# Decay products of half the tiles moved to GpSimd, the second evacuation copy to ScalarE, short unread products into the mixer's second bank

## The chip, the core and the metric

The kernel runs on one core of one Trainium2 chip. The metric is the device time of one execution in microseconds. Its engines go by the names of the profile: PE is TensorE, DVE is VectorE, ACT is ScalarE, POOL is GpSimd, SP is SyncE. Each works through its own queue in order; they meet only through semaphores.

## What is computed

One decoder layer, batch 8, sequence 256, width 128, all in float32: a state-space mixer, cross attention with 16 heads, and a mixture of 8 experts of which each token takes two; a layer norm follows each of the three. Cut to what matters here:

```python
# mixer (B_SZ, L = 8, 256; 4 heads of 64; the kernel uses chunks of one tile of 128 positions)
Lmat = jnp.exp(_segsum(a))                       # decays, lower triangle
scores = jnp.einsum('bcln,bcsn->bcls', Ck, Bk)
M = scores[:, None] * Lmat                       # the decay products
Yd = jnp.einsum('bhcls,bcshp->bclhp', M, Xc)
y = ((Yd + Yo) + xh * D) * jax.nn.silu(z)
x = layernorm(x + (x + rms(y) @ W_out))          # x1
# cross attention
atten = jax.nn.softmax(jnp.einsum('bqhd,bkhd->bhqk', q, k) / jnp.sqrt(8), axis=3)
out = jnp.einsum('bhqk,bkhv->bqhv', atten, v).reshape(b, s, d) @ Wo.T + bo
x = layernorm(x + out)                           # x2
# experts: the two best of 8 per token, silu(x w0) * (x w1), then wo, weighed and summed
```

## The kernel before

**Stages.** A front (0 to some 48 us) loads, normalises and projects. A long middle follows, one list of stages (`middle_order`, line 249) that every engine walks through in the same order, each doing the stages that it has a function for. After it come the expert tiles (39 of 128 rows, about 270 to 393 us) and the last norm.

**Units.** The mixer works on 16 tiles `t` of 128 positions, two per batch. The attention works on 64 pairs of heads, eight per batch. The middle runs over steps `n` from -43 to 63. Step `n` holds the scores, exponentials and weighing of pair `n`, and, 13 pairs ahead (`LEAD`), the scores and row maxima of pair `n + 13`; the maxima are needed ahead of the exponentials of their batch. So the first maxima are those of step -13.

**The attention's loop.** In `scores` PE writes eight small products, four into the bank pair of the exponentials and four into that of the maxima, but waits first for the previous reduction (`nmax`) and the previous exponentials (`probs`). DVE's `maxima` reduces a bank pair to four columns in one instruction (line 1203). ACT's `exps` takes the exponential of the other pair (line 1513). From step 33 on the maxima alternate between two bank pairs. PE's `weigh` multiplies the probabilities with the values into the bank `AV` (line 900), and after each two of four groups a half of the sums is complete: `evacuate(b, 0)` (step 8b+5) and `evacuate(b, 1)` (step 8b+9) copy it to `avT`, before on ACT (line 1521) and DVE (line 1211). PE may only write the next group into `AV` once the copy is done (`av_lo`, `av_hi`). `divide`, `turn_heads`, `out_project`, `x2_norm` (line 1241), `split_x2`, `gate_top` and `rank_chosen` of the batch follow in later steps, and POOL's `place_chosen` sends its rows out with four indirect DMAs (line 1698).

**The mixer inside the steps.** Tile `t` has its `mix_matrix` in step `tile_step(t)`; for tiles 8 to 15 that is -8, -4, 0, 4, 8, 12, 16, 20. Around it stand, in steps relative to that one: POOL's scaling of the inputs (-5) and subtraction of the running sums (`mask_decays`, -3, line 1623), ACT's `mix_exps` (-1, lines 1465 and 1468) that makes the decays, DVE's `mix_matrix` (0, line 1145) that multiplies the decays of the four heads with the tile's scores, 128 x 512 elements, and PE's `mix` (+3, line 799) that needs the product, after which DVE sums and POOL gates `y` (line 1645). Of every even tile PE also computes a state in `mix_matrix` (line 781), in the bank `MIX`, and ACT copies it out (line 1477). The normalised x1 of a batch (`mix_norm`, line 1188) follows nine steps after the product of its second tile: for batches 3 to 6 in steps -3, 5, 13 and 21.

**Bank `MIX`.** The mixer's small products on PE share it one after the other (state, turned y, projection, turned x1, query). PE's helper `mix_bank.wait()` waits until the last reader of that bank has finished.

**Unread products.** `unread_step` and `unread` issue products of a constant whose result nobody reads.

Of the kernel before, what the change touches and what calls it, by code (L numbers as in the profile page):

```python
# [13 lines left out]
ACT = mybir.ActivationFunctionType  # L14
ALU = mybir.AluOpType
AX_X = mybir.AxisListType.X

P = 128
B = 8
S = 256  # L20
D = 128
NT = B * S // P
TPS = S // P
DI = 256
NS = 32
NH = 4
# [7 lines left out]
GR = AH // GJ  # L34
# [8 lines left out]
BANK = 512  # L43
# [30 lines left out]
SPLIT_LAG, ROWS_LAG = 0, 3  # L74
COLUMN_HALVES = (slice(0, P // 2), slice(P // 2, P))
# [189 lines left out]
def middle_order():  # L265

    piece = 0
    for n in range(FIRST_STEP, NPAIR):
# [30 lines left out]
        if UNREAD_FROM <= n < 4 and n != 2 or n >= ALL_MAXIMA - 1:  # L299
            yield "unread_step", n  # L300
        elif n % PAIRS_B == GR - 1:
            yield "unread_step", n
    for h, half_tile in enumerate(expert_halves()):
        yield from END_HALVES.get(h, ())
        if 0 <= h - CLEAR_FROM < NE:
            yield "clear_rows", h - CLEAR_FROM
        yield from half_tile
# [27 lines left out]
def build(nc, A, out):  # L335
    ctx = ExitStack()
    with ctx:
# [340 lines left out]
        def tensor_program():  # L678
# [86 lines left out]

            def score_tiles():
                q.wait_ge(s["bcT"], NT // GROUP)
                for t in range(NT):
                    at, g = in_group(t)
                    m = TE.matmul(bank(t % GROUP)[:, g * P:(g + 1) * P], bcT[at, g, 0, :], bcT[at, g, 1, :],  # L770
                                  start=True, stop=True, tile_position=(at.start, 0))
                m.then_inc(s["score_mm"], 1)
# [275 lines left out]
            middle = dict(unread_step=unread_step, mix_matrix=mix_matrix, mix=mix, turn_mixed=turn_mixed, mix_project=mix_project,  # L1048
# [10 lines left out]
        def vector_program():  # L1059
# [79 lines left out]
            def mix_matrix(t):  # L1139
                if t == TURNED_SUMS:  # L1140
                    q.wait_ge(s["fall"], TURNED_SUMS)
                    V.memset(AV, 0.0).then_inc(s["steps_v"], 1)
                q.wait_ge(s["score"], GROUP)
                q.wait_ge(s["decay"], t + 1)
                V.tensor_tensor(decay[:, t % 3], decay[:, t % 3], scores[:, t, :].unsqueeze(1).to_broadcast([P, NH, P]),  # L1145
                                ALU.mult).then_inc(s["mat"], 1)
# [58 lines left out]

            def evacuate(b, half):
                if half:
                    q.wait_ge(s["av_mm"], GR * (b + 1))
                    q.wait_ge(s["heads_t"], TPS * b)
                    q.wait_ge(a["init_dram"], INIT)  # L1210
                    V.tensor_copy(avT[:, BANK:], AV).then_inc(s["av_hi"], 1)
# [154 lines left out]
            for stage, *at in front_order():  # L1366
                if stage in front:
                    front[stage](*at)
            middle = dict(mix_matrix=mix_matrix, mix=mix, mix_residual=mix_residual, mix_norm=mix_norm,
                          query=query, maxima=maxima, evacuate=evacuate,  # L1370
# [31 lines left out]
        def scalar_program():  # L1402
# [113 lines left out]
            def evacuate(b, half):  # L1516
                if half == 0:
                    q.wait_ge(s["av_mm"], GR * b + GR // 2)
                    q.wait_ge(s["heads_t"], TPS * b)
                    q.wait_ge(a["init_dram"], INIT)  # L1520
                    C.activation(avT[:, 0:BANK], AV, ACT.Identity).then_inc(s["av_lo"], 1)
# [77 lines left out]
        def pool_program():  # L1599
# [17 lines left out]
            def mask_decays(t):  # L1617
                if t < TURNED_SUMS:
                    return
                wide = cs_wide[:, t % 4]  # L1620
                q.wait_ge(a[f"cs{t % 4}"], 16 * len(range(t % 4, t + 1, 4)) - 16 * (t % 4 < TURNED_SUMS))
                q.wait_ge(s["steps_a"], DEC_SET)
                G.tensor_tensor(wide, wide, cs[:, t, :].unsqueeze(2).to_broadcast([P, NH, P]), ALU.subtract).then_inc(s["diff"], 1)

# [115 lines left out]
            middle = dict(mask_decays=mask_decays, scale_inputs=scale_inputs, mix=mix, turn_mixed=turn_mixed,  # L1740
# [83 lines left out]
```

## Time and profile before

| | us |
|---|---|
| median of 3 runs | 420.87 |
| lowest, highest | 419.69, 422.19 |
| the profiled execution | 419.4 |
| its span | 418.0 |

| engine | busy us of the span | share |
|---|---|---|
| PE | 347.5 | 83% |
| DVE | 292.7 | 70% |
| ACT | 235.1 | 56% |
| POOL | 230.0 | 55% |

The profile is that of one execution. Times in its views count from the start of the span. A timeline lists instructions in order of time, with start, duration, engine, line, operation, output and input, and in brackets how long the engine sat idle before it and on what. The granted clock is the share of full speed (2.4 GHz) that TensorE was allowed; at half it runs at 1.2 GHz. An average over the whole span hides that its stages have different limits, so the views are read stage by stage.

### The profile page before, as it was taken

The numbers are of one execution on the slowest core, as the hardware profiler recorded it, in microseconds if no ns is written. First come the engines' busy times: TensorE is split into PE (matmuls) and PEld (weight loads), VectorE is DVE, ScalarE is ACT, GpSimd is POOL, SyncE is SP. The second block draws the span as 40 slices with busy tenths as digits, with TensorE's granted clock in tenths as the row PEclk, the third lists the DMA queues.
The fourth block names the chain that finished last, engine by engine and source line by source line (L and its number), as shares of the span: only waits on it lengthen the run. The fifth ranks groups of instructions, "written<-read, shape, count | busy, mean of one in ns | idle before, by whom it ended". The sixth has DMA issues, their size and how long they took to land.

```text
span 418.0 us, 8987 instructions
## 1 busy us (share of the span) xinstructions
PE 347.5 (83%) x2849; PEld 238.1 (57%) x2849; DVE 292.7 (70%) x836; ACT 235.1 (56%) x460; POOL 230.0 (55%) x341
## 2 busy tenths in 40 slices
PE   1999977888877879898878899988997999999900
PEld 1666645555434445454444445467876998998800
DVE  3555645888788897878796737386775777777737
ACT  2677544432667565455577677734634656656513
POOL 2660598845444444271569788546574455455525
PEclk9999999999999998989999999999998999999955
DMA  8933322626515040322624353211112211111054
GB/s 267 333 109 107 93 76 69 203 83 192 165 31 165 5 139 5 92 73 77 194 68 124 119 159 100 70 33 39 52 41 82 72 41 52 51 42 45 29 168 150
DMA packets 44461, 41.97 MB, mean 100 GB/s; under 512 B 4560, under 2 KB 38416, under 8 KB 44416
## 3 DMA queue, kind: packets, MB, share of 16 engines
q1 hardware_dynamic: 41136, 35.10, 28.6%
q0 software_dynamic: 2272, 4.69, 3.1%
q10 hardware_dynamic: 1008, 1.61, 1.1%
q8 instruction: 25, 0.41, 0.5%
q14 instruction: 20, 0.16, 0.1%
HBM read 26.36 MB, written 14.75 MB: 98 GB/s over the span
## 4 chain that ended last, share of the span: by engine, by line
PE 56%; DVE 21%; issue 7%; POOL 7%; ACT 4%; DMA 2%; another core or an unknown queue 2%; ACTq 0%; DVEq 0%; POOLq 0%
PE banks L1010 12%; DVE nm L1203 8%; PE banks L1037 6%; PE banks L1025 4%; PE banks L695 4%; PE banks L852 4%; PE banks L900 3%; PE banks L1038 2%; PE banks L752 2%; DVE ctx_in L1145 2%; PE banks L930 2%; PE banks L799 2%; PE banks L843 1%; PE banks L760 1%
## 5 line engine op out<-in xcount | busy, mean ns | idle before, releaser
L1203 DVE TENSOR_REDUCE nm<-banks 128x4 f32<-128x1024 f32 x64 | 78.0, 1219 | 17.8 <-PE banks L843 13.4
L1513 ACT ACTIVATE probs_all<-banks 128x1024 f32<-128x1024 f32 x64 | 65.4, 1022 | 37.3 <-PE banks L852 30.5
L1010 PE MATMUL banks<-w_split,scores_in 128*128 x234 | 65.2, 413 | 0.0
L852 PE MATMUL banks<-scores_in 32*128 32x256 f32 x256 | 32.8, 331 | 19.8 <-DVE nm L1203 12.3
L1010 PEld LDWEIGHTS banks<-w_split,scores_in 128*128 128x128 f32 x234 | 41.3, 191 | 7.9 <-issue 1.1
L1335 DVE TENSOR_TENSOR ctx_in<-ctx_in,banks 128x512 f32<-128x512 f32 x39 | 26.8, 687 | 26.5 <-ACT ctx_in L1560 22.7
L1698 POOL DMA_INDIRECT slots_dram<-rows,place_u x32 | 31.8, 995 | 23.6 <-DVE count L1295 16.1
L1720 POOL DMA_INDIRECT y_dram<-x,scatter_u x39 | 38.4, 984 | 11.4 <-POOL x L1716 9.5
L852 PEld LDWEIGHTS banks<-scores_in 32*128 32x128 f32 x256 | 19.9, 186 | 42.9 <-DVE nm L1203 21.4
L1560 ACT ACTIVATE ctx_in<-banks 128x512 f32<-128x512 f32 x39 | 23.3, 599 | 35.8 <-PE banks L1010 35.0
L1037 PE MATMUL banks<-w_split,scores_in 128*128 x156 | 39.6, 331 | 2.9 <-ACT scores_in L1566 2.2
L900 PE MATMUL banks<-probs_all,vals 128*9 128x256 f32 x512 | 40.4, 388 | 0.2
L1716 POOL TENSOR_TENSOR x<-x,scores_in 128x128 f32<-128x128 f32 x36 | 15.4, 429 | 35.9 <-DVE x L1356 35.8
L1038 PE MATMUL banks<-w_split,scores_in 128*128 x156 | 35.1, 225 | 0.0
L843 PE MATMUL banks<-scores_in 32*128 32x256 f32 x256 | 32.8, 333 | 2.5 <-DVE nm L1203 2.1
L1037 PEld LDWEIGHTS banks<-w_split,scores_in 128*128 128x128 f32 x156 | 29.7, 191 | 5.6 <-issue 4.1
L1710 POOL TENSOR_TENSOR w_split<-ctx_in,w_split 128x512 fp32r<-128x512 f32 x24 | 30.0, 1270 | 5.1 <-ACT w_split L1546 5.1
L1038 PEld LDWEIGHTS banks<-w_split,scores_in 128*128 128x128 f32 x156 | 30.2, 193 | 1.3
L1341 DVE TENSOR_TENSOR scores_in<-banks,scores_in 128x512 fp32r<-128x512 f32 x39 | 26.7, 685 | 2.4 <-ACT scores_in L1566 2.4
L1645 POOL TENSOR_TENSOR y<-y,proj 128x256 f32<-128x256 f32 x16 | 13.7, 854 | 21.4 <-DVE y L1167 21.4
L1566 ACT ACTIVATE scores_in<-banks 128x512 fp32r<-128x512 f32 x39 | 23.4, 599 | 2.9 <-PE banks L1025 1.4
L1572 ACT ACTIVATE x<-banks,scores_in 128x128 f32<-128x128 f32 x39 | 14.3, 368 | 18.8 <-PE banks L1038 15.2
(228 smaller groups left out, 805.9 us busy)
## 6 DMA issues: line engine op xcount, KB each, us to landing
scores_in<-k_dram SPq DMA_DIRECT2D x32, 128.0 KB, 2.7
scores_in<-q_dram SPq DMA_DIRECT2D x32, 128.0 KB, 2.7
ctx_in<-in_L_ffn_w SPq DMA_DIRECT2D x16, 256.0 KB, 2.9
cs_wide<-cs_dram SPq DMA_DIRECT2D x14, 256.0 KB, 3.6
scores_in<-slots_dram SPq DMA_DIRECT2D x39, 65.0 KB, 1.9
k_dram<-split_qk SPq DMA_DIRECT2D x8, 256.0 KB, 2.5
q_dram<-split_qk SPq DMA_DIRECT2D x8, 256.0 KB, 2.3
ctx_in<-in_L_ffn_wo SPq DMA_DIRECT2D x8, 256.0 KB, 3.2
```

Source lines behind the costliest of these rows:

```text
L843: return TE.matmul(maxima_of(n)[:, i * BANK + k * S:i * BANK + (k + 1) * S], queries[rows_j, ring, r, k * P:(k + 1) * P], keys[rows_j, rin ...
L852: return TE.matmul(EXPS[:, i * BANK + k * S:i * BANK + (k + 1) * S], keys[rows_j, ring, r, k * P:(k + 1) * P], queries[rows_j, ring, r, :] ...
L900: m = TE.matmul(AV[32 * j:32 * j + HD + 1, r % 2 * S:(r % 2 + 1) * S], vals[:, TPS * b + k, GR * j + r, :], probs(2 * quad + j // 2)[:, j ...
L1010: m = TE.matmul(up_bank(i, j), xT[:, i % XT, xh, :], all_weights[:, c + j * FF:][:, bass.ds(expert_at[i], FF)], start=n == 0, stop=n == 2)
L1037: TE.matmul(yb[:, 0:2 * D], hsT[:, slot, 0, c * P:(c + 1) * P], w, start=c == 0, stop=False)
L1038: m = TE.matmul(yb[:, 0:D], hsT[:, slot, 1, c * P:(c + 1) * P], all_weights[:, W_OUT + 2 * c * D:][:, bass.ds(expert_at[i], D)], start=Fal ...
L1203: V.tensor_reduce(most, maxima_of(n).rearrange("p (j k q) -> p j k q", j=2, k=TPS), AX_X, ALU.max, negate=True).then_inc(s["nmax"], 1)
L1335: V.tensor_tensor(hid[:, slot, :], sil[:, slot, :], up_bank(i, 1), ALU.mult).then_inc(s["hid"], 1)
L1513: C.activation(probs(n).rearrange("p j k q -> p (j k q)"), EXPS, ACT.Exp, scale=SCALE).then_inc(s["probs"], 1)
L1698: G.indirect_dma_start(slots_dram[:, :], bass.IndirectOffsetOnAxis(ap=place_u[:, b % 2, i:i + 1], axis=0), rows[:, b % 2, i // TPS, i % TP ...
L1710: G.tensor_tensor(rest, raw, head.bitcast(F32), ALU.subtract).then_inc(s["w_lo"], 1)
L1720: G.indirect_dma_start(y_dram[:, :], bass.IndirectOffsetOnAxis(ap=scatter_u[:, i:i + 1], axis=0), y, None).then_inc(a[f"y_out{i % Y_RING}" ...
```

## The change

Three edits. POOL does `mix_matrix` for tiles 8 to 15, in the place in the list where DVE did it; DVE keeps tiles 0 to 7. ACT does both halves of `evacuate`, and DVE none. At the end of nine steps PE issues one more unread product, of 256 (`S`) or 128 (`P`) columns, into `MIX`, after waiting for that bank's last reader.

```diff
+UNREAD_IN_MIX = {1: S, 4: S, 5: P, 8: S, 9: P, 13: S, 16: S, 17: P, 24: S}
+MATRIX_BY_POOL = 8
...
             yield "unread_step", n
+        if n in UNREAD_IN_MIX:
+            yield "unread_in_mix", UNREAD_IN_MIX[n]
...
+            def unread_in_mix(width):
+                mix_bank.wait()
+                TE.matmul(MIX[:, 0:width], ident, kv[:, 0:width], start=True, stop=True)
...
                 if t == TURNED_SUMS:
                     q.wait_ge(s["fall"], TURNED_SUMS)
                     V.memset(AV, 0.0).then_inc(s["steps_v"], 1)
+                if t >= MATRIX_BY_POOL:
+                    return
                 q.wait_ge(s["score"], GROUP)
...
-            def evacuate(b, half):
-                if half:
-                    q.wait_ge(s["av_mm"], GR * (b + 1))
-                    q.wait_ge(s["heads_t"], TPS * b)
-                    q.wait_ge(a["init_dram"], INIT)
-                    V.tensor_copy(avT[:, BANK:], AV).then_inc(s["av_hi"], 1)
...
             def evacuate(b, half):
-                if half == 0:
-                    q.wait_ge(s["av_mm"], GR * b + GR // 2)
-                    q.wait_ge(s["heads_t"], TPS * b)
-                    q.wait_ge(a["init_dram"], INIT)
-                    C.activation(avT[:, 0:BANK], AV, ACT.Identity).then_inc(s["av_lo"], 1)
+                q.wait_ge(s["av_mm"], GR * b + (half + 1) * GR // 2)
+                q.wait_ge(s["heads_t"], TPS * b)
+                q.wait_ge(a["init_dram"], INIT)
+                C.activation(avT[:, half * BANK:(half + 1) * BANK], AV, ACT.Identity).then_inc(s["av_hi" if half else "av_lo"], 1)
...
+            def mix_matrix(t):
+                if t < MATRIX_BY_POOL:
+                    return
+                q.wait_ge(s["score"], GROUP)
+                q.wait_ge(s["decay"], t + 1)
+                G.tensor_tensor(decay[:, t % 3], decay[:, t % 3], scores[:, t, :].unsqueeze(1).to_broadcast([P, NH, P]),
+                                ALU.mult).then_inc(s["mat"], 1)
```

## Rows read from the trace of the kernel before

**Rows 1.** The page: the span, and the chain that ended last by engine.
```profile
span 418.0 us, 8987 instructions
...
PE 56%; DVE 21%; issue 7%; POOL 7%; ACT 4%; DMA 2%; another core or an unknown queue 2%; ACTq 0%; DVEq 0%; POOLq 0%
```
**Rows 2.** Timeline of DVE, steps 1 and 2: start, us, operation [idle before].
```profile
110.21 1.23 DVE L1203 TENSOR_REDUCE nm<-banks 128x4 f32<-128x1024 f32 x1
112.08 1.23 DVE L1203 TENSOR_REDUCE nm<-banks 128x4 f32<-128x1024 f32 x1 [0.64 <-PE banks L843]
```
**Rows 3.** Timeline of DVE, steps 12 and 13, 16 and 17, 20 and 21.
```profile
137.83 1.23 DVE L1203 TENSOR_REDUCE nm<-banks 128x4 f32<-128x1024 f32 x1 [0.33 <-PE banks L843]
...
140.51 1.21 DVE L1203 TENSOR_REDUCE nm<-banks 128x4 f32<-128x1024 f32 x1
...
149.35 1.22 DVE L1203 TENSOR_REDUCE nm<-banks 128x4 f32<-128x1024 f32 x1
...
151.38 1.54 DVE L1145 TENSOR_TENSOR ctx_in<-ctx_in,scores 128x512 f32<-128x512 f32 x1
152.85 1.21 DVE L1203 TENSOR_REDUCE nm<-banks 128x4 f32<-128x1024 f32 x1
...
162.61 1.23 DVE L1203 TENSOR_REDUCE nm<-banks 128x4 f32<-128x1024 f32 x1 [0.33 <-PE banks L843]
...
164.83 1.22 DVE L1203 TENSOR_REDUCE nm<-banks 128x4 f32<-128x1024 f32 x1
```
**Rows 4.** Two lines by themselves, product and subtraction: ns least/median/most, first and last start.
```profile
L1145 DVE TENSOR_TENSOR ctx_in<-ctx_in,scores x16: 674/872/1540, 49.3 to 164.2; 128x512 f32<-128x512 f32 x16
L1623 POOL TENSOR_TENSOR cs_wide<-cs_wide,cs x14: 1032/1035/1042, 52.7 to 151.3; 128x512 f32<-128x512 f32 x14
```
**Rows 5.** Timeline of DVE, the writes of x1 in steps 5 and 13.
```profile
120.58 1.64 DVE L1188 TENSOR_SCALAR x<-r,mv,rs 128x128 f32<-128x128 f32 x2
...
141.65 0.75 DVE L1188 TENSOR_SCALAR x<-r,mv,rs 128x128 f32<-128x128 f32 x2
```
**Rows 6.** Timeline of PE at the end of step 17.
```profile
152.57 0.38 PE L940 MATMUL banks<-first,x_in 128*128 128x128 f32 x2
154.11 0.38 PE L852 MATMUL banks<-scores_in 32*128 32x256 f32 x1 [1.16 <-DVE nm L1203]
```
**Rows 7.** Stretches: PE, PEld, DVE, ACT, POOL busy, granted clock, DMA, GB/s.
```profile
156.00:158.00 2.00, 1.91 (x17) 1.29 (x20) 1.61 (x8) 1.63 (x3) 1.67 (x6) 0.57 0.00 0
```
**Rows 8.** Timeline of PE, first product of the scores of steps 11, 12, 19, 20.
```profile
132.90 0.35 PE L852 MATMUL banks<-scores_in 32*128 32x256 f32 x1 [0.27 <-DVE nm L1203]
...
137.24 0.38 PE L852 MATMUL banks<-scores_in 32*128 32x256 f32 x1
...
156.18 0.46 PE L852 MATMUL banks<-scores_in 32*128 32x256 f32 x1
...
162.02 0.38 PE L852 MATMUL banks<-scores_in 32*128 32x256 f32 x1
```
**Rows 9.** ACT: timeline of steps 17 and 18, and its copy's line by itself.
```profile
153.27 0.62 ACT L1534 ACTIVATE rows<-x_in 128x512 f32<-128x512 f32 x1
...
154.66 1.02 ACT L1513 ACTIVATE probs_all<-banks 128x1024 f32<-128x1024 f32 x1 [0.38 <-PE banks L852]
...
L1521 ACT ACTIVATE avT<-banks x8: 572/573/603, 120.5 to 263.4; 128x512 f32<-128x512 f32 x8
```
**Rows 10.** Timelines of POOL and ACT, first and fifth batch placed: fourth DMA, ACT's restart.
```profile
180.59 0.96 POOL L1698 DMA_INDIRECT slots_dram<-rows,place_u  x1 [0.30 <-issue]
...
182.32 0.60 ACT L1489 ACTIVATE first<-banks 128x512 f32<-128x512 f32 x1 [1.86 <-PE banks L810]
...
256.62 0.97 POOL L1698 DMA_INDIRECT slots_dram<-rows,place_u  x1 [0.30 <-issue]
...
258.36 1.02 ACT L1513 ACTIVATE probs_all<-banks 128x1024 f32<-128x1024 f32 x1 [1.30 <-PE banks L852]
```
**Rows 11.** The chain that ended last, the last batch's second copy.
```profile
272.55 0.69 DVE avT L1211
```

More of the change, by code:

```diff
@@ L1047, in tensor_program @@
                     front[stage](*at)
-            middle = dict(unread_step=unread_step, mix_matrix=mix_matrix, mix=mix, turn_mixed=turn_mixed, mix_project=mix_project,
+            middle = dict(unread_step=unread_step, unread_in_mix=unread_in_mix, mix_matrix=mix_matrix, mix=mix, turn_mixed=turn_mixed, mix_project=mix_project,
                           turn_x1=turn_x1, query=query, scores=scores, maxima_out=maxima_out, weigh=weigh,
@@ L1369, in vector_program @@
             middle = dict(mix_matrix=mix_matrix, mix=mix, mix_residual=mix_residual, mix_norm=mix_norm,
-                          query=query, maxima=maxima, evacuate=evacuate,
+                          query=query, maxima=maxima,
                           divide=divide, out_project=out_project, x2_norm=x2_norm, gate_top=gate_top, choose=choose,
@@ L1739, in pool_program @@
                 G.tensor_scalar(w_out[:, c, :], w_out[:, c, :], rms_w[:, c:c + 1], 0.5 * float(np.sqrt(DI)), ALU.mult, ALU.mult).then_inc(s["consts_g"], 1)
-            middle = dict(mask_decays=mask_decays, scale_inputs=scale_inputs, mix=mix, turn_mixed=turn_mixed,
+            middle = dict(mask_decays=mask_decays, mix_matrix=mix_matrix, scale_inputs=scale_inputs, mix=mix, turn_mixed=turn_mixed,
                           mix_residual=mix_residual, out_project=out_project, split_maxima=split_maxima, choose=choose, place_chosen=place_chosen,
```

## The prediction

> **What bounds the kernel now.** I read the chain of waits first. PE holds 56% of it and DVE 21% [rows 1], so DVE work counts only where the two engines wait for each other. That is the attention loop, some 76 to 237 us into the span. One of its steps is: PE writes the scores of two heads, DVE reduces them to maxima, and only then may PE write the next scores into the same bank (two banks are in use only from step 33 on). The timeline of DVE shows the floor of such a step: two reductions start 1.87 us apart, and DVE is idle for 0.64 of it, waiting for PE [rows 2]. So DVE has 0.64 us per step for other work, and only what goes beyond costs time. Steps are called n below, as in the code; tile t of the mixer has its product at step 4(t-10), so tiles 8 to 15 stand at steps -8, -4, ... 20.
>
> **The products leave DVE.** The product on DVE takes 0.67 us when it is alone and 0.87 in the median [rows 4]; against 0.64 of free time it costs 0.03 to 0.23 where nothing else is in the step. Tiles 8 to 12 are such cases: 0 to 1.15 together; I take 0.4, because their steps are mostly held by PE's own queue. The last three share their step with other work, and there the distance of two reductions less 1.87 is the price. Tile 13: 137.83 to 140.51, 2.68, so 0.81 too long. Tile 14: 149.35 to 152.85, 3.50; the reduction could start where the product does, at 151.38, so 1.47 is on offer. Tile 15: 162.61 to 164.83, 2.22, so 0.35 [rows 3].
>
> **They arrive on POOL.** The nearest row is POOL's subtraction on the same shape, also with a broadcast operand: 1.035 us [rows 4]. I take 1.03; eight of them are 8.2 us on an engine that is idle for long stretches of this stage. POOL's queue now waits there for ScalarE's decay of the tile; behind it stands the subtraction for the next tile, for which ScalarE waits a step and a half later, and then POOL's gating of y at step 4(t-10)+3. PE needs the product only at that step too, three floor steps (5.6 us) after, against two POOL instructions of 1.03. So it is covered; were the cover gone, each would cost up to 1.03.
> What is not covered is contention. DVE's normalisation of x1 comes one step after tiles 9, 11 and 13 (steps -3, 5 and 13), as a pair of writes: 0.75 us with little beside it, 1.64 beside POOL's work [rows 5]. Now POOL has product and subtraction back to back there. Bounds for a pair: no change, or both writes wait for a whole POOL instruction, 0.75 + 2 x 1.03 = 2.8. I take about 1.6 (the row of the pair that already lies beside POOL): the pair of step 13 loses 0.85, step -3 loses 0.3, step 5 nothing. That eats tiles 8 to 13: 0.4 + 0.81 - 0.85 - 0.3, about **0**. Ends: a gain of 1.2 (nothing given back) or a loss of 3.6, worked out below.
>
> **The second half of the weighed sums goes to ScalarE.** The copy takes 0.573 us there [rows 9] instead of 0.69 on DVE [rows 11]. It now stands behind split_x2 in ScalarE's queue and in front of the next exponentials; PE's next weighing waits for it, and so does all that PE has queued behind that. At step 17 this bites. PE's transposition of x2 ends at 152.57 + 0.38, a short unread product (below) follows it, and the next scores start at 153.25 instead of 154.11 [rows 6], 0.86 of tile 14's 1.47. But ScalarE copies the rows until 153.89 [rows 9], then the halves until 154.4, then the square of the mixer (before, it lay between 153.89 and 154.66, so 0.77 at most; I take 0.5), so the exponentials start at 154.85, where before they started at 154.66 [rows 9], and end at 155.87. The scores of step 19 wait for them: 155.9 instead of 156.18 [rows 8]. So tile 14 brings **0.3** of 1.47.
> At steps 25, 33, 41, 49 and 57 (batches 2 to 6) the copy's 0.57 is hidden by another wait. POOL there issues four indirect DMAs, and ScalarE starts again 0.77 us after the fourth has ended: 180.59 + 0.96 = 181.55 and 182.32 at the first batch, 256.62 + 0.97 = 257.59 and 258.36 at the fifth [rows 10]; the three batches between are alike. Scores that come 0.57 later still come before that. The cost is 0 to 0.57 per batch; I take 0. For the last batch DVE's copy lies on the chain [rows 11]; behind it come the ranks of the last but two batches. Without it 0 to 0.69 is gained, and ScalarE's transposed hidden rows come 0.5 later; I take **0.4**.
>
> **The nine unread products.** One of 256 columns keeps PE some 0.5 us, one of 128 some 0.3 (estimates from the transposition of 2 x 128 columns, 0.38 [rows 6]). Most stand in front of scores that wait for a reduction, and there cost nothing. Two wait for the mixer's bank behind ScalarE's state (steps 8 and 16); they end just ahead of the reduction. Cost 0 to 0.3 each, in the terms above where it counts.
> Their worth lies in the clock. Steps 11 and 19 have the same list of work on PE. Step 11 takes 137.24 - 132.90 = 4.34 us, step 19 162.02 - 156.18 = 5.84 [rows 8], and in 156 to 158 the granted clock is 0.57, so for most of it the lower of the two levels, 1.2 GHz [rows 7]. It fell after two idle gaps of PE of 1.16 us, of which [rows 6] has the second. The unread products of steps 16 and 17 stand in these gaps, and the second gap is closed by the product's leaving too. I take it that the clock stays up: **1.5**. A second fall, 177 to 180, lies inside the wait for POOL [rows 10] and is worth 0.
>
> **Sum.** 0 + 0.3 + 1.5 + 0.35 + 0.4 = 2.55 us; nothing behind step 20 is seen to take it back, since the loading of weights starts at step 36 and runs relative to the steps. The profiled execution took 419.4 us (418.0 of span [rows 1] and 1.4 around it), 1.5 below the median of 420.87. So 416.9 for an execution like the profiled one, and 420.87 - 2.5 = **418.4** for the median, 0.6% less. What a measurement can tell here is about 0.5%, 2.1 us: below 418.8 is faster, above 423.0 slower.
>
> **The rivals.**
> *The clock falls all the same*, in step 19 or in another step that PE bounds. For it: gaps of like length elsewhere in the loop come without a fall, so the gap alone doesn't decide, and PE still waits for ScalarE at step 18. Then 1.0 is left: 419.9.
> *Nothing is given back and the median gains more than the profile*: the norm pairs stay as they are (1.2 more), and the median run, 1.5 slower than the profiled one, loses a fall more. Half of both: 417.0.
> *The norm pairs are locked out* by POOL: each of six writes waits for a whole POOL instruction. A pair then takes 2.8 instead of 1.64 (step 5) and 0.75 (step 13), for step -3 the mean of the two: 1.2 + 2.0 + 1.6 = 4.8 lost, 1.2 won by tiles 8 to 13, so 3.6 worse than my sum: 422.0, **slower than before**. It decides from the point where the three pairs together lose more than 1.2 + 2.5. Against it: at 120.58 POOL was busy throughout, and the pair took 1.64, not 2.8 [rows 5]. The Trainium skill says this on its page "SBUF — State Buffer", "Who interferes with whom": GpSimd shares one pair of ports with VectorE, an instruction of VectorE with two SBUF inputs, or in a two-port mode, competes for it, and the second to issue blocks until the first has finished. By that rule the pairs wait fully; the longer pair of [rows 5] agrees with it in direction, and a sum by it is this rival's.
> *ScalarE's copy is not hidden* in batches 2 to 6: 5 x 0.57 = 2.85 on top, 421.3. For it: from step 33 on the scores often wait for exponentials. Against it: [rows 10].
>
> **How the numbers follow.** Forecast 0.47 (its own range 417.4 to 419.4), clock 0.18, more gain 0.17, locked pairs 0.09, copy not hidden 0.09. Faster by over 0.5% takes six tenths of the forecast, nearly all of the third and some 0.03 of the clock case: 0.48. Slower needs two of the bad cases together (422.0 + 1.5 is 423.5): 0.07. The rest, 0.45, is within. The range goes from 415.9, a full 1.2 and 1.3 below the forecast, to 421.5, which leaves out half of the locked pairs.
>
> **What would show it.** In the profile after: POOL's product at 1.03 to 1.1; reductions 1.87 apart after the half divisions of steps 12 and 20; norm pairs of 1.6, not 2.8; no granted clock below 1 around step 19, and that step at 4.3 us; ScalarE's second copy between rows and square, with the exponentials of step 18 right behind; the restart 0.77 after the fourth indirect DMA unchanged. I am wrong if steps 25 to 27 grow by 0.5 each batch, if the clock falls elsewhere in the loop, or if the gain up to step 24 is gone by the first expert tile.

## The result: slower by 0.9%

The changed kernel takes 424.73 us in the median of 30 runs (420.25 to 430.83), the kernel before 419.94 in the median of 30 runs beside it (417.71 to 431.41). The ratio is 1.0094, 95% interval [1.0071, 1.0117]. In a later round, beside its parts, it was 1.0067 [1.0031, 1.0102]. Ratios and intervals leave out each kernel's executions that took over 1.5% longer than its fastest, while the medians are over all, so a ratio is not the quotient of the two medians (1.1% apart here). The forecast was 418.4 with a range up to 421.5, so the time lies outside the range, on the other side.

**The profile after.** The page: span, busy time by engine, and the chain that ended last by engine.

```profile
span 427.4 us, 9010 instructions
...
PE 361.4 (85%) x2867; PEld 246.0 (58%) x2867; DVE 284.3 (67%) x820; ACT 238.2 (56%) x468; POOL 236.9 (55%) x349
...
PE 62%; DVE 17%; issue 7%; ACT 5%; DMA 3%; POOL 3%; another core or an unknown queue 1%; SPq 0%; ACTq 0%; DVEq 0%; POOLq 0%
```

Beside [rows 1], DVE lost 8.4 us of work (292.7 to 284.3) and its share of the chain fell from 21% to 17%, as the change means it to. But PE's busy time rose by 13.9 us, far more than nine short products can cost, and PE's share of the chain rose from 56% to 62%. PE does the same work more slowly, and that is the granted clock. This profiled execution took 428.86 us at a mean granted clock of 0.943 (0.965 in the profile before), and one fall of the clock in it, at 78 us, even lies ahead of the first edited step. So the steps below are read from a second profile of the same kernel (`e13_after_again`: 423.41 us, span 422.1, clock 0.957).

Where the time goes, from the distances of two of DVE's reductions (start to start, us). The last column is the kernel of this study with the lowest median (`e9_halves_last_copy`), to which the text comes at the end.

| steps | what stands there | before | changed | lowest |
|---|---|---|---|---|
| -4 | tile 9's product | 2.15 | 1.82 | 1.82 |
| -3 | writes of x1, batch 3 | 2.38 | 3.22 | 2.37 |
| 4 and 8 | tiles 11 and 12 | 3.87 | 3.73 | 3.73 |
| 5 | writes of x1, batch 4 | 2.70 | 2.62 | 2.07 |
| 12 | tile 13 | 2.68 | 1.87 | 1.87 |
| 13 | writes of x1, batch 5 | 1.86 | 3.16 | 2.30 |
| 15 | scores, bound by PE | 5.12 | 6.69 | 5.12 |
| 16 to 18 | tile 14, copy | 7.65 | 9.71 | 6.60 |
| 19 | scores, bound by PE | 5.61 | 4.34 | 4.34 |
| 20 | tile 15 | 2.22 | 1.87 | 1.87 |
| 25 and 26 | copy, POOL's four DMAs | 5.86 | 5.93 | 5.86 |

The products' steps came out as forecast: steps 12 and 20 at the floor of 1.87 [rows 2, 3], and tiles 9, 11 and 12 gave 0.47. The loss stands in the steps of the writes of x1 (+0.84, -0.08, +1.30) and in steps 15 to 18 (+3.63). In the first profile steps -2 and -1 are 3.04 longer as well (1.91 and 3.41 became 2.40 and 5.96).

**The writes of x1.** Timeline of DVE in the second profile of the changed kernel, the pairs of steps -3, 5 and 13 (start, us, of both writes together):

```profile
101.92 2.16 DVE L1198 TENSOR_SCALAR x<-r,mv,rs 128x128 f32<-128x128 f32 x2
...
121.46 1.56 DVE L1198 TENSOR_SCALAR x<-r,mv,rs 128x128 f32<-128x128 f32 x2
...
141.60 2.10 DVE L1198 TENSOR_SCALAR x<-r,mv,rs 128x128 f32<-128x128 f32 x2
```

And POOL at the same times:

```profile
101.73 1.26 POOL L1632 TENSOR_TENSOR ctx_in<-ctx_in,scores 128x512 f32<-128x512 f32 x1
102.96 1.04 POOL L1625 TENSOR_TENSOR cs_wide<-cs_wide,cs 128x512 f32<-128x512 f32 x1
...
121.62 1.32 POOL L1632 TENSOR_TENSOR ctx_in<-ctx_in,scores 128x512 f32<-128x512 f32 x1
122.90 1.03 POOL L1625 TENSOR_TENSOR cs_wide<-cs_wide,cs 128x512 f32<-128x512 f32 x1
...
141.33 1.28 POOL L1632 TENSOR_TENSOR ctx_in<-ctx_in,scores 128x512 f32<-128x512 f32 x1
142.57 1.04 POOL L1625 TENSOR_TENSOR cs_wide<-cs_wide,cs 128x512 f32<-128x512 f32 x1
```

Lay the ends side by side. In step -3 the subtraction ends at 102.96 + 1.04 = 104.00 and the pair at 104.08. In step 13 they end at 143.61 and 143.70. In step 5 the pair started first, the product got in between its two writes, and ended at 122.94; the pair ended at 123.02. Each time a write that finds POOL at work waits until that instruction is over, and the next POOL instruction slips in before the second write. A pair without POOL beside it takes 0.59 to 0.60 (batches 6 and 7).

The rows of the kernel before already say the same. Its POOL timeline around the three pairs, two of which are [rows 5]:

```profile
101.73 1.03 POOL L1623 TENSOR_TENSOR cs_wide<-cs_wide,cs 128x512 f32<-128x512 f32 x1
...
120.52 0.61 POOL L1639 TENSOR_TENSOR xdec<-xdt,dec 128x256 f32<-128x256 f32 x1
121.09 1.04 POOL L1623 TENSOR_TENSOR cs_wide<-cs_wide,cs 128x512 f32<-128x512 f32 x1
...
141.02 1.03 POOL L1623 TENSOR_TENSOR cs_wide<-cs_wide,cs 128x512 f32<-128x512 f32 x1
```

The pair of 1.64 began at 120.58, waited for the 0.61 instruction until 121.13 and for the next until 122.13, and ended at 122.22. It was short because it met a short instruction and not because the engines share.

DVE's own product waited in the same way before the change. Nine of the 16 took 0.87 to 1.54 us instead of 0.67 or 0.68, and each of the nine ended 0.54 to 0.56 after the POOL instruction that was running when it began. Tile 14's, the 1.54 at 151.38 in [rows 3], ended 0.54 after this subtraction:

```profile
151.34 1.04 POOL L1623 TENSOR_TENSOR cs_wide<-cs_wide,cs 128x512 f32<-128x512 f32 x1
```

So the median of 0.87 in [rows 4] is a wait for POOL as well, and not what the product costs DVE by itself.

**TensorE and its clock.** PE in the second profile: the transposition of x1 in steps -2 and 14, the next scores, and the weighing of step 18.

```profile
104.14 0.44 PE L836 MATMUL banks<-first,x 128*128 128x128 f32 x2 [1.58 <-DVE x L1198]
...
143.75 0.44 PE L836 MATMUL banks<-first,x 128*128 128x128 f32 x2 [0.39 <-DVE x L1198]
...
144.88 0.38 PE L860 MATMUL banks<-scores_in 32*128 32x256 f32 x1 [0.70 <-DVE nm L1213]
...
159.89 0.62 PE L908 MATMUL banks<-probs_all,vals 128*9 128x256 f32 x8 [0.48 <-ACT avT L1523]
```

Stretches of that profile (bounds and length in us; PE, PEld, DVE, ACT, POOL busy; granted clock; DMA; GB/s):

```profile
104.00:106.00 2.00, 1.86 (x11) 1.35 (x12) 1.30 (x3) 0.38 (x1) 0.00 (x0) 1.00 0.22 72
...
147.00:157.00 10.00, 9.54 (x65) 4.32 (x58) 5.94 (x13) 4.05 (x6) 4.97 (x7) 0.51 0.49 146
```

and of the first:

```profile
106.00:108.00 2.00, 0.43 (x5) 0.22 (x5) 2.00 (x3) 0.00 (x0) 1.84 (x2) 1.00 0.28 89
108.00:115.00 7.00, 7.00 (x34) 4.44 (x34) 4.04 (x6) 2.00 (x4) 0.00 (x0) 0.57 0.29 86
```

At 147 us, three microseconds after the pair of step 13, the clock falls to the lower of its two levels (1.2 GHz) for about 10 us, and PE is busy for 9.54 of them: work that PE bounds at half speed. In the first profile the same happens at 108 us, right after PE sat idle through the pair of step -3.

### The profile page after: what moved, and what is told of

It reads as the page before. It is cut to its first block, busy times and chain, and to the rows that moved or that the text cites. A ratio compares the mean times of both kernels' runs of the same rounds, so it can differ in the third digit from the quotient of the medians.

```text
span 427.4 us, 9010 instructions
## 1 busy us (share of the span) xinstructions
PE 361.4 (85%) x2867; PEld 246.0 (58%) x2867; DVE 284.3 (67%) x820; ACT 238.2 (56%) x468; POOL 236.9 (55%) x349
## 3 DMA queue, kind: packets, MB, share of 16 engines
q0 software_dynamic: 2272, 4.69, 3.1%
## 4 chain that ended last, share of the span: by engine, by line
PE 62%; DVE 17%; issue 7%; ACT 5%; DMA 3%; POOL 3%; another core or an unknown queue 1%; SPq 0%; ACTq 0%; DVEq 0%; POOLq 0%
PE banks L1018 12%; DVE nm L1213 7%; PE banks L1045 6%; PE banks L860 5%; PE banks L699 4%; PE banks L1033 4%; PE banks L908 4%; PE banks L756 3%; PE banks L851 2%; PE banks L1046 2%; PE banks L807 2%; PE banks L843 2%; PE banks L828 1%; DVE x L1198 1%; PE banks L938 1%
## 5 line engine op out<-in xcount | busy, mean ns | idle before, releaser
L860 PE MATMUL banks<-scores_in 32*128 32x256 f32 x256 | 33.0, 332 | 11.8 <-DVE nm L1213 5.7
L851 PE MATMUL banks<-scores_in 32*128 32x256 f32 x256 | 34.1, 345 | 1.7 <-DVE nm L1213 1.0
L756 PE MATMUL banks<-kv,first 128*128 128x256 f32 x86 | 26.9, 430 | 0.0
```

The costliest lines, as they stand in the source:

```text
L756: TE.matmul(EXPS[:, 0:S], ident, kv[:, 0:S], start=True, stop=True)
L851: return TE.matmul(maxima_of(n)[:, i * BANK + k * S:i * BANK + (k + 1) * S], queries[rows_j, ring, r, k * P:(k + 1) * P], keys[rows_j, rin ...
L860: return TE.matmul(EXPS[:, i * BANK + k * S:i * BANK + (k + 1) * S], keys[rows_j, ring, r, k * P:(k + 1) * P], queries[rows_j, ring, r, :] ...
```

## The experiments

Theory L: each write of x1 on DVE waits for the POOL instruction that is running, PE waits for the writes, and its clock falls behind the longer wait. Rivals: the copy (C), the unread products (U), POOL as the slower engine (K). Ratios are to the kernel before on the same chip.

| kernel | median us | before | ratio [95%] |
|---|---|---|---|
| e1_product | 423.44 | 421.60 | 1.0017 [0.9979, 1.0056] |
| e2_copy | 422.94 | 421.60 | 1.0017 [0.9978, 1.0056] |
| e3_unread | 419.69 | 421.60 | 0.9949 [0.9914, 0.9985] |
| e4_dve_keeps_three | 419.83 | 421.60 | 0.9964 [0.9931, 0.9997] |
| e5_late_product | 424.74 | 419.99 | 1.0056 [1.0018, 1.0094] |
| e6_covered | 420.04 | 419.99 | 1.0008 [0.9974, 1.0042] |
| e7_halves | 416.71 | 419.99 | 0.9903 [0.9869, 0.9938] |
| e8_copy_back | 418.32 | 419.99 | 0.9958 [0.9926, 0.9991] |
| e9_halves_last_copy | 416.36 | 420.51 | 0.9885 [0.9829, 0.9940] |
| e10_quarters | 419.85 | 420.51 | 0.9996 [0.9960, 1.0031] |
| e11_before_halves | 420.01 | 420.51 | 0.9978 [0.9942, 1.0013] |
| e12_halves_no_unread | 418.82 | 420.51 | 0.9940 [0.9906, 0.9974] |
| e13_after_again | 424.80 | 421.34 | 1.0067 [1.0031, 1.0102] |
| e14_without_copy | 425.89 | 421.34 | 1.0105 [1.0073, 1.0136] |
| e15_without_unread | 423.70 | 421.34 | 1.0039 [1.0010, 1.0068] |
| e16_product_again | 423.64 | 421.34 | 1.0056 [1.0022, 1.0089] |

**One part at a time.** The three kernels from the kernel before; first the products alone (`MATRIX_BY_POOL = 8`, copies as before):

```diff
-UNREAD_IN_MIX = {1: S, 4: S, 5: P, 8: S, 9: P, 13: S, 16: S, 17: P, 24: S}
+UNREAD_IN_MIX = {}
```

> GpSimd's products alone: copy and unread products as before. Theory L (each write of x1 on VectorE waits for the GpSimd instruction that is running, TensorE then waits for the reduction behind, and its clock falls after the longer gap): the pairs of writes in steps -3 and 13 stay at 2.1 us, as in the changed kernel, and the time is 422 to 426, against 419.9 before. Theory C (ScalarE's second copy costs the time) and theory U (the unread products hold up the scores): 418 to 420.

The copies alone:

```diff
-MATRIX_BY_POOL = 8
+MATRIX_BY_POOL = NT
```

> ScalarE's second copy alone: the products stay on VectorE and there are no further unread products. Theory L: 419 to 420.5, with the pairs of writes as before (1.32 in step -3, 0.75 in step 13). Theory C: 422 to 424, most of the loss of the changed kernel. Theory U: 419 to 420.5.

The unread products alone (`MATRIX_BY_POOL = NT`, copies as before):

> The nine unread products alone. Theory L: 417.5 to 420; if they keep the clock up at step 19, that step takes 4.3 us where it took 5.6 to 5.8 before, and the mean granted clock is higher than 0.965. Theory U: 422 to 424, with single steps longer where the products stand. Theory C: as theory L.

The kernel before takes 421.60 on this chip, where the expectations had 419.9, so their bands are read as differences. With the products alone the pairs are 2.17 and 2.09, and the clock falls at 104 and 148 us, behind both; but the median is 1.8 us above before, just short of theory L's 2.1 to 6.1, and the ratio doesn't separate it from no change. The copies alone, 1.3 above where theory C had 2.1 to 4.1, are not told from no change either. The unread products alone gain 0.5%. Theory U falls; C isn't borne out; L has its pairs and its falls here, but not yet its time.

**VectorE keeps three products.** From the changed kernel:

```diff
-MATRIX_BY_POOL = 8
+MATRIX_BY_POOL = (8, 10, 12, 14, 15)
...
-                if t >= MATRIX_BY_POOL:
+                if t in MATRIX_BY_POOL:
                     return
+                q.wait_ge(s["mat"], t)
```

> The changed kernel, but VectorE keeps the products of tiles 9, 11 and 13, those that stand one step ahead of a pair of writes of x1; GpSimd does 8, 10, 12, 14 and 15. Theory L: the pairs of steps -3 and 13 come down from 2.1 to 1.3 and 0.75 or less, the clock falls no oftener than before, and the time is 417.5 to 420. Theories C and U: 423 to 424.5, like the changed kernel.

0.9964 instead of 1.0094, and the pairs at 1.33, 1.64 and 0.75, as before the change; no fall of the clock behind them. The copies and the unread products are still in. With tiles 9, 11 and 13 back on DVE the loss is gone.

**The same products, two steps later in the list.**

```diff
-TILE_LAGS = (('mix_square', 5), ('mix', 3), ('mix_matrix', 0), ...
+TILE_LAGS = (('mix_square', 5), ('mix', 3), ('late_product', 2), ('mix_matrix', 0), ...
...
-            def mix_matrix(t):
+            def late_product(t):
```

> The changed kernel, but GpSimd makes each product two steps later, behind the pair of writes of x1 instead of beside it; all eight products stay on GpSimd. Theory L (the writes wait for the running GpSimd instruction, and the clock falls after the longer wait of TensorE): the pairs of steps -3 and 13 come down from 2.16 and 2.09 to 1.3 and 0.75, no fall of the clock at steps -2 and 14, and the time is 0.2 to 0.8% below before, like the kernel in which VectorE keeps three products. Theory K (GpSimd is simply the slower engine for this product: 1.3 us a piece, and its consumers wait): 0.5 to 1.2% above before, with TensorE waiting for the product at its third step.

The ratio is 1.0056, as theory K had it. POOL's timeline in steps 13 and 14,

```profile
147.33 1.04 POOL L1625 TENSOR_TENSOR cs_wide<-cs_wide,cs 128x512 f32<-128x512 f32 x1
148.33 1.28 POOL L1632 TENSOR_TENSOR ctx_in<-ctx_in,scores 128x512 f32<-128x512 f32 x1
```

DVE's,

```profile
147.59 2.10 DVE L1198 TENSOR_SCALAR x<-r,mv,rs 128x128 f32<-128x128 f32 x2
```

and PE's in step -5:

```profile
98.23 0.69 PE L807 MATMUL banks<-xdt,ctx_in 128*64 128x64 f32 x16 [1.26 <-issue]
```

A later place in the list is not a later time: POOL has no wait between the two stages, so the product now follows the subtraction at once, and the pair still meets both and takes 2.10. In step -3 it met the product alone and took 1.10. And PE, which had 5.6 us of cover, now waits, as theory K had it too: POOL's late product ends at 98.13, and PE idles 1.26 in front of the mix of step -5, which is 1.32 longer (3.20 to 4.52). But this edit made that wait; in the changed kernel step -5 takes 3.20, as before. The expectation of theory L was wrong about what the edit does, so this run doesn't decide between the theories.

**Cover TensorE's gap and leave the collision.** In `turn_x1`, unread products in front of the wait for x1, for batches 3 and 5:

```diff
-                q.wait_ge(s["x1"], TPS * b + 2)
                 mix_bank.wait()
+                for width in {3: (S, S), 5: (S,)}.get(b, ()):
+                    TE.matmul(MIX[:, S:S + width], ident, kv[:, 0:width], start=True, stop=True)
+                q.wait_ge(s["x1"], TPS * b + 2)
```

> The changed kernel with unread products of 2 x 256 and 256 columns in front of the transpositions of x1 of batches 3 and 5 (steps -2 and 14), inside TensorE's wait for the delayed writes: the collision stays, TensorE works through the gap. If the clock is a loss of its own, behind the gap: the pairs still take 2.1, the falls at steps -2 and 15 go, and the time is 1 to 1.5% below the changed kernel's, between 0.3% below and 0.3% above before. If the delay of the writes alone makes the loss and the clock falls whatever TensorE does: within 0.3% of the changed kernel, 0.6 to 1.2% above before.

Timeline of PE in step -2, of DVE's pair, and stretches of the same kernel:

```profile
106.05 1.13 PE L836 MATMUL banks<-kv,first 128*128 128x256 f32 x4
107.71 0.44 PE L839 MATMUL banks<-first,x 128*128 128x128 f32 x2 [0.53 <-DVE x L1203]
```

```profile
105.48 2.17 DVE L1203 TENSOR_SCALAR x<-r,mv,rs 128x128 f32<-128x128 f32 x2
```

```profile
104.00:116.00 12.00, 10.89 (x76) 6.54 (x74) 9.79 (x11) 5.46 (x12) 6.79 (x10) 1.00 0.42 124
144.00:160.00 16.00, 14.29 (x148) 7.86 (x149) 13.14 (x22) 10.99 (x21) 8.36 (x12) 1.00 0.30 93
```

The collision is there in full (2.17 and 2.11), the gap of 1.58 is 0.53 (in step 14 the 0.39 is closed, while a wait of 0.68 for the next reduction stays), and the clock stays at full speed through both places. The time is back at that of before, 1.0008: without the falls the collision just eats what the products gain. From step -7 to step 24 this profile wins 1.36 us on the one of before, and 1.27 of that is step 19. The runs beside the profile say the same: the mean granted clock, in the median of all runs, is 0.951 and 0.956 in the two rounds of the changed kernel, 0.963 here and 0.960 to 0.964 in the kernel before on four chips. So the clock is the loss, and the collision starts it.

**Shorter POOL instructions.** Product and subtraction in two instructions each:

```diff
-                G.tensor_tensor(wide, wide, cs[:, t, :].unsqueeze(2).to_broadcast([P, NH, P]), ALU.subtract).then_inc(s["diff"], 1)
+                for half in (slice(0, NH // 2), slice(NH // 2, NH)):
+                    m = G.tensor_tensor(wide[:, half], wide[:, half], cs[:, t, half].unsqueeze(2).to_broadcast([P, NH // 2, P]), ALU.subtract)
+                m.then_inc(s["diff"], 1)
...
+                for half in (slice(0, NH // 2), slice(NH // 2, NH)):
+                    part = decay[:, t % 3, half]
+                    m = G.tensor_tensor(part, part, scores[:, t, :].unsqueeze(1).to_broadcast([P, NH // 2, P]), ALU.mult)
+                m.then_inc(s["mat"], 1)
```

> The changed kernel with GpSimd's product and subtraction each cut into two instructions of 128 x 256. If a write of x1 waits for the end of the GpSimd instruction that is running (theory L): the pairs of steps -3 and 13 come down from 2.1 to 1.0 to 1.5 us, since a write now waits for half as much, and the falls of the clock behind them become rarer; the time is from 0.4% below to 0.5% above before. If both engines share bandwidth instead, instruction by instruction no matter how long: the pairs stay at 2.0 to 2.2 and the time 0.6 to 1.2% above before.

Timelines of DVE and POOL with halves (POOL's row holds both halves of the product):

```profile
102.81 1.30 DVE L1198 TENSOR_SCALAR x<-r,mv,rs 128x128 f32<-128x128 f32 x2
...
121.49 1.01 DVE L1198 TENSOR_SCALAR x<-r,mv,rs 128x128 f32<-128x128 f32 x2
...
141.08 1.23 DVE L1198 TENSOR_SCALAR x<-r,mv,rs 128x128 f32<-128x128 f32 x2
```

```profile
102.62 1.41 POOL L1636 TENSOR_TENSOR ctx_in<-ctx_in,scores 128x256 f32<-128x256 f32 x2
```

POOL does more work than in the changed kernel (1.41 instead of 1.27 per product), in the same places, and the kernel is 1% faster than before: 0.9903. So POOL's being the slower engine for this product (theory K) is not what costs the time. The pair of step -3 ends at 104.11, the second half at 104.03. The expected time was too cautious: no fall of the clock is left in the attention's loop of this profile, and up to step 24 it wins 3.65 us on the one of before, of which 1.27 is step 19.

In four instructions each:

> The changed kernel with GpSimd's product and subtraction in four instructions of 128 x 128 each. If a write of x1 waits for the end of one GpSimd instruction, the pairs follow the length of a piece: some 0.45 us a piece (an estimate: 1.28 whole, 0.72 a half, so some 0.16 to 0.17 fixed and 1.1 for the work), and pairs of 0.7 to 1.1 in steps -3, 5 and 13, where halves gave 1.30, 1.01 and 1.23. Time 0.8 to 1.2% below before. If the gain of the halves came from elsewhere: pairs of 1.0 to 1.3 again.

The three pairs, and the product's line (x32: ns least/median/most):

```profile
104.83 0.76 DVE L1199 TENSOR_SCALAR x<-r,mv,rs 128x128 f32<-128x128 f32 x2
...
122.97 0.74 DVE L1199 TENSOR_SCALAR x<-r,mv,rs 128x128 f32<-128x128 f32 x2
...
142.38 0.74 DVE L1199 TENSOR_SCALAR x<-r,mv,rs 128x128 f32<-128x128 f32 x2
```

```profile
L1637 POOL TENSOR_TENSOR ctx_in<-ctx_in,scores x32: 449/456/503, 92.8 to 164.0; 128x128 f32<-128x128 f32 x32
```

The pairs do what was expected; the time, 0.9996, does not. The profile has a fall of the clock at 88 us, in steps -9 and -8 (3.86 and 3.01 where halves take 2.90 and 2.43), ahead of the first pair concerned. Over all its runs the mean granted clock is 0.965 in the median, with halves 0.972. What starts the fall there wasn't tried; the covered kernel's profile has one at the same place (3.45 and 4.69).

And the kernel before the change with its subtraction in halves (the first of the two edits above alone):

> The kernel before the change, with GpSimd's subtraction alone cut into two instructions. If writes wait for the running GpSimd instruction: the pair of step 5, which waited for the rest of one instruction and then for the whole subtraction (1.64), takes 1.1 to 1.25; those of steps -3 and 13, beside one subtraction alone, stay at 1.2 to 1.35 and 0.6 to 0.9. Time 0 to 0.4% below before. If the engines share bandwidth: 1.6, 1.3 and 0.75 as before, and the same time.

```profile
102.60 1.21 DVE L1188 TENSOR_SCALAR x<-r,mv,rs 128x128 f32<-128x128 f32 x2
...
121.28 1.21 DVE L1188 TENSOR_SCALAR x<-r,mv,rs 128x128 f32<-128x128 f32 x2
...
141.93 0.90 DVE L1188 TENSOR_SCALAR x<-r,mv,rs 128x128 f32<-128x128 f32 x2
```

1.21, 1.21 and 0.90, where [rows 5] has 1.64 and 0.75 for the last two. All three lie in the bands worked out from waiting for one instruction at a time; sharing would have left 1.6 in step 5. The time isn't told from no change.

**The copies and the unread products around the better versions.** The kernel in which VectorE keeps three, with the copies as before the change:

> The kernel in which VectorE keeps the products of tiles 9, 11 and 13, with the two copies of the weighed sums back on ScalarE and VectorE, as before the change. If the copy brings what was forecast (0.4 us at the last batch, nothing in batches 2 to 6): 0 to 1 us more than with both copies on ScalarE, so 0 to 0.5% below before. If ScalarE's second copy costs time (theory C): 0.6 to 1.2% below before.

Halves, with ScalarE's second copy for the last batch only:

```diff
             def evacuate(b, half):
+                if half and b < B - 1:
+                    return
                 q.wait_ge(s["av_mm"], GR * b + (half + 1) * GR // 2)
```

> The changed kernel with GpSimd's products and subtractions in halves, and ScalarE's second copy for the last batch only; VectorE copies the second half of batches 0 to 6, as before the change. Step 18, 2.73 in every kernel with ScalarE's copy and the products moved, goes back to 2.2 to 2.3: 0 to 0.6 us less than the kernel with halves and all copies on ScalarE, so 0.9 to 1.2% below before. If ScalarE's copies of batches 1 to 6 do no harm or bring something: the same as with halves, within 0.2%, or above it.

Halves without the unread products:

> The changed kernel with GpSimd's products and subtractions in halves, without the nine unread products. If they are what keeps the clock up in steps 9 to 19: falls come back there (step 11 at 4.9 or step 19 at 5.6 us, where the kernel with halves has 4.35 twice), and the time is 1.5 to 3.5 us above that with halves, 0.1 to 0.7% below before. If the shorter gaps of TensorE alone keep it up: 4.35 in both steps, and the time as with halves, 0.9 to 1.1% below before.

The copy costs 0.5 in step 18: 2.73 with it, 2.23 and 2.24 without, and PE's row at 159.89 above shows the wait for it. In batches 3 and 4 it is neither gain nor loss: steps 33 and 41 are 0.28 shorter, and the step behind gives 0.15 to 0.38 of it back. All of this is below what the ratios can tell (0.9964 and 0.9958; 0.9903 and 0.9885). Without the unread products the profile shows no fall in the loop, against the expectation, but its execution had a mean granted clock of 0.976, while ten of the twelve runs have 0.960 or 0.961, where the seven with halves and unread products have 0.965 to 0.974; the median is 418.82. The unread products seem to be worth something there. The intervals of the two ratios overlap, though, and where those ten runs lose their time isn't shown.

**The parts together, on one chip.** The parts by themselves added up to no loss, so the whole was run beside its parts:

> The changed kernel once more, beside its parts on one chip. The parts by themselves, measured against before, came to +0.2% (products), +0.2% (copies) and -0.5% (unread products), which is no loss in sum, where the whole lost 0.94%. If the loss is the collision with GpSimd's instructions and the clock behind it: 0.4 to 1.2% above before, the pairs of steps -3 and 13 at 2.1 to 2.2, falls of the clock at steps -2 or 15 in the profile. If it was that one chip: within 0.3% of before.

> The changed kernel with the two copies as before the change: products on GpSimd and unread products. If the copies work against the rest only when the products have moved (interaction): clearly below the changed kernel, by 0.4% or more. If they don't matter: within 0.3% of it, with step 18 at 2.2 instead of 2.7 us.

> The changed kernel without the unread products: products on GpSimd and all copies on ScalarE. If the unread products hold the clock up elsewhere in the loop: 0.2 to 0.8% above the changed kernel. If they are what costs time next to the collision (TensorE behind in steps 8 to 17): at or below it.

> GpSimd's products alone once more, on the same chip as the whole. If the collision makes the loss: 0.2 to 1.2% above before, a fall of the clock behind the pair of step -3 or 13, or both, in the profile. If the products by themselves cost nothing: within 0.2%.

The products alone lose 0.56%, and this time their interval excludes no change; all four kernels of this round have the whole products, and all four lose. Part of the missing sum was the first measurement of the products, whose interval reached up to 0.56%. Even with the second, the parts come to 0.2% (0.56 + 0.17 - 0.51), and their intervals are too wide to say whether that differs from the whole's 0.67%. Without the copies the loss is 1.05%, not smaller than the whole's 0.67%, which ends theory C; step 18 is at 2.11, as expected. Without the unread products it is 0.39%, with an interval that overlaps the whole's: they don't rescue the changed kernel. In its second profile the one of step 16 runs while the clock is down (1.22 us, 0.70 at full clock), and steps 16 and 17 take 3.75 and 3.24, where the kernel without them, whose fall also ends earlier, has 2.15 and 2.28.

All 18 profiles together, by the time that PE waited for x1 in step -2, and by the pair of step 13:

| step -2: wait of PE | profiles | clock fell in steps -2 or -1 |
|---|---|---|
| 1.57 to 1.59 | 6 | 5 |
| 0.17 to 0.75 | 12 | 0 |

| step 13: the pair | profiles | clock fell in steps 14 to 16 |
|---|---|---|
| 2.09 to 2.10, gap not covered | 7 | 6 |
| 2.11, gap covered | 1 | 0 |
| 0.74 to 1.25 | 10 | 0 |

The seventh in the second table is the late product, whose clock had come back from another fall only some 6 us earlier.

## Why the prediction was wrong, point by point

**The step that failed** is the price of the contention: "I take about 1.6 (the row of the pair that already lies beside POOL): the pair of step 13 loses 0.85, step -3 loses 0.3, step 5 nothing", with the argument against the rival that "at 120.58 POOL was busy throughout, and the pair took 1.64, not 2.8". That row was read without POOL's rows beside it. They show two full waits, for an instruction of 0.61 and one of 1.04. The pair's time is not a property of the pair but of the instructions that it meets, and the change put one of 1.27 in front of the one of 1.04. The losses were 0.84, -0.08 and 1.30, together 2.06, where 1.15 was forecast. The gain up to tile 13 that they were to cancel is as forecast or a little more, so this term alone misses by 0.9. The whole miss is larger: 2.5 us less were forecast, and 0.94%, 3.9 us, more were measured. Beside the pairs it holds 1.5 for a fall of the clock that was to go, 0.4 for the last copy, of which nothing is seen, and, the largest part, the falls behind the longer waits (steps 15 to 18: +3.63).

The locked pairs were a rival, at 0.09. Its mechanism is what happened; its price was too high (4.8 for the three pairs). It put two whole POOL instructions on top of 0.75, which is itself a pair that had waited; in the traces a pair starts when the first instruction is already under way and ends 0.08 to 0.09 after the second. The rule of the Trainium skill, page "SBUF — State Buffer", "Who interferes with whom", which stood beside it, is borne out by pairs that follow the length of the instruction: 2.1 whole, 1.0 to 1.3 in halves, 0.75 in quarters. The same section of the Trainium skill says that reductions never contend on this chip. The traces agree: DVE's 64 take 1.19 to 1.23 us before and after, beside POOL's work or not.

**The second failure** is the clock, "I take it that the clock stays up: 1.5". Step 19 did go back to 4.34, but so it did in all 17 other profiles, that of the copies alone among them: the fall of [rows 7] was seen in one execution, and nothing shows it to be a cost of the kernel that the change could take away. A fall in another step was a rival, at 0.18, but it was priced as the 1.5 not won and no more, and no term asked what a longer wait of PE, which the contention was forecast to make, does to the clock: step 15 is 1.57 longer in one profile and 2.15 in the other, steps -2 and -1 3.04 longer in one.

**The rest**, by its terms. Tiles 8 to 12: 0.47 against 0.4, in part by luck, since 0.33 of it is tile 9's, where the working had at most 0.23 for one tile; that product had waited for POOL and took 1.08. Tile 13: 0.81 as said. Tile 14: 0.3 was forecast; at full clock steps 16 to 18 go from 7.65 to 7.08 with all copies on ScalarE and to 6.60 without, so 0.57 and 1.05, but in the changed kernel the fall swallows it. Tile 15: 0.35 as said. The copy in batches 2 to 6: nothing, as said; in step 25 the changed kernel wins 0.58 and step 26 gives 0.65 back. The last batch's copy: 0.4 was forecast and isn't seen. From the last reduction to the start of DVE's third expert tile, which stands behind the copy in DVE's queue, it is 41.37 us before and 41.13 in `e9_halves_last_copy`, where of the second copies only that one is moved; to the tenth it is 68.16 and 68.66. The seven profiles with that copy on DVE differ by over 1 us among themselves at either mark, so a gain of 0.4 is neither shown nor excluded. The product on POOL: 1.03 was taken from the subtraction, and it takes 1.27; on the chain that still costs nothing by itself, but a write waits that much longer.

```profile
L1632 POOL TENSOR_TENSOR ctx_in<-ctx_in,scores x8: 1266/1274/1326, 95.3 to 172.9; 128x512 f32<-128x512 f32 x8
L1625 POOL TENSOR_TENSOR cs_wide<-cs_wide,cs x14: 1030/1038/1045, 52.9 to 162.8; 128x512 f32<-128x512 f32 x14
```

(The two lines by themselves in the first profile after, as in [rows 4].) By full-clock terms the change is about even, +2.06 for the pairs against 0.47 + 0.81 + 0.57 + 0.35 = 2.20 for the tiles; what then remains for the 0.9% is the clock, as the covered kernel shows with 1.0008.

## What to carry to other kernels

Before moving work to POOL, look in the timelines for the DVE instructions that will run beside it, and lay POOL's ends beside theirs: writes like those of x1 wait until POOL's instruction is over, so the price is the length of that instruction and not a share of it; reductions don't wait. If the two must meet, cut POOL's work into pieces: here two halves each, with 0.14 us more work per product, turned +0.9% into -1.0%. Pieces are no end in themselves: quarters shortened the pairs further, but their time is not told from that of before. And a new wait of PE in a loop that PE bounds has a second price, the clock; a fall seen in one profile is no term of a sum until a second profile has it too.

## What the runs showed that was not expected

- POOL's cost of the same product is linear in its size, 456, 728 and 1274 ns for 128, 256 and 512 elements per partition: 0.27 us for 128 elements and 0.18 fixed. The subtraction of the same shape, whose broadcast operand repeats each element 128 times in a row, takes 1.04, and 0.61 in halves.
- A single profile of this kernel tells little about the clock: apart from those behind the two collisions, the falls in the attention's loop come at places that vary from profile to profile. One place lies ahead of the changed kernel's first edited step, 76 to 78 us: there the clock fell in the three of 18 profiles in which PE waited 0.57 to 0.90 us for the DMA of the first scores, in one of three with 0.20 to 0.42, and in none of twelve without that wait.
- PE's idle time alone doesn't tell where the clock falls: before the change PE waits 1.16 us for the reduction of step 13 (scores at 141.78 us) without a fall behind it, while the changed kernel's 0.39 and 0.70 in step 14 had one.
